# Graph layer: a weight column split of 40 and 44, two head tiles on ScalarE, earlier gathers and an earlier branch

### Which function is being tuned?

```python
# x: 50000 x 128, 25000 edges (src, dst), sorted by dst; H = 4 heads of DH = 32
x_i, x_j = x[dst], x[src]
key   = (x_i @ Wk + bk).reshape(-1, H, DH)
msg   = (x_j @ Wm + bm).reshape(-1, H, DH)
query = (x_j @ Wq + bq).reshape(-1, H, DH) / sqrt(DH)
scores = sum(query * key, axis=2)
e     = exp(scores - segment_max(scores, src)[src])      # softmax over edges of one src
alpha = e / segment_sum(e, src)[src] * count(src)[src]   # 1 where src occurs once
out   = segment_sum(msg * alpha, dst)                    # N x 128
h     = out @ W1 + b1
h     = relu((h - mean(h, 0)) * rsqrt(var(h, 0) + eps) * gamma + beta)
y     = layernorm(x + h @ W2 + b2)
```

### What was edited?

- The two lists are loaded by two queues (SyncE and ScalarE), the first 96 rows without waiting for the fill of the tile; ScalarE converts the source list.
- The source list is turned by TensorE during the order test, and `indexed`, which releases the gathers, is given at the end of the branch on the order. Marks, the other two lists and the count for the late branch are put between the first stages of the sort.
- `SENT` falls from 27 to 20: GpSimd scatters 40 columns where it had 54, TensorE gets 44 where it had 30. VectorE makes one mask a turn (`tile_hit`), from which ScalarE makes the shares of two heads; VectorE makes the other two.
- GpSimd builds a third of the selection matrix `sel`; VectorE copies the rest later, and clears `sc` later.
- TensorE reads `late` and branches ahead of the sums, with the code of the sums in both branches. All three pieces of the first edge group come ahead of the rest row on VectorE.

```diff
-SENT = 27
+SENT = 20
...
+        def load_list(eng, a, edges_, done):
+            eng.dma_start(raw[0:LIST, a:a + SORT],
+                          edges_[0:LIST * SORT].rearrange("(p n) -> p n", p=LIST)).then_inc(done, 16)
+            eng.wait_ge(raw_clear, 1)
+            eng.dma_start(raw[LIST:LP, a:a + SORT],
+                          edges_[LIST * SORT:LP * SORT].rearrange("(p n) -> p n", p=LP - LIST)).then_inc(done, 16)
+            eng.dma_start(raw[LP:LP + 1, a:a + E - LP * SORT],
+                          edges_[LP * SORT:E].rearrange("(p n) -> p n", p=1)).then_inc(done, 16)
...
-            sp.wait_ge(raw_clear, 1)
-            for a, edges_ in ((0, dst), (SORT, src)):
...
+            load_list(sp, 0, dst, dst_in)
...
+            load_list(act, SORT, src, src_in)
+            act.wait_ge(src_in, 48)
+            act.activation(pay, raw[:, SORT:2 * SORT], ACT.Identity).then_inc(pay_made, 1)
...
+            for i, (a, t) in enumerate(placed):
+                act.wait_ge(hit_made, i + 1)
+                if i >= 2:
+                    act.wait_ge(spread_used, i - 1)
+                for h in range(H // 2, H):
+                    ins = act.activation(shares[:, i % 2, h * TILES:(h + 1) * TILES], tile_hit[:, i % 2, :],
+                                         ACT.Identity, scale=weight[:, a, t, h:h + 1])
+                ins.then_inc(act_spread, 1)
...
+            dve.wait_ge(turned, 1)
+            index(src_i, 1, N - 1.0)
             dve.wait_ge(order_dve, 2)
...
             with dve.Else():
+                dve.sem_inc(sorted_keys, 1)
+                dve.sem_inc(indexed, 1)
                 dve.sem_inc(dve_step, step.local - before)
-            dve.sem_inc(sorted_keys, 1)
...
-            dve.wait_ge(turned, 1)
-            for m, (dest, top) in enumerate(((dst_i, N - 1.0), (src_i, N - 1.0), (out_i, 2.0 * SKIP))):
...
-            dve.sem_inc(indexed, 1)
...
-            v = sort(va, vb, 2)
+            v = sort(va, vb, 2, (same_before, same_behind, count_late, keep_late))
...
             for i, (a, t) in enumerate(placed):
                 if i >= 2:
+                    dve.wait_ge(act_spread, i - 1)
                     dve.wait_ge(spread_used, i - 1)
+                dve.tensor_scalar(tile_hit[:, i % 2, :], cols[:, 0:TILES], place[:, 1, a, t:t + 1], None,
+                                  ALU.is_equal).then_inc(hit_made, 1)
                 dve.tensor_scalar(spot[:, i % 2, :], cols[:, 0:P], place[:, 0, a, t:t + 1], None, ALU.is_equal)
-                for h in range(H):
+                for h in range(H // 2):
...
-            first_edges(0)
+            for j in range(len(first_z)):
+                first_edges(j)
             step(dve.tensor_scalar(rest_row[:, 0:D], restw[0:1, :], -1.0, None, ALU.mult))
...
             for i in range(len(placed)):
                 pe.wait_ge(spread_made, i + 1)
+                pe.wait_ge(act_spread, i + 1)
...
             pe.wait_ge(mx_kept, SHADE)
             pe.wait_ge(m_kept, SHADE)
-            turn_weights(0)
...
             late = pe.value_load(late_i[0:1, 0:1], min_val=0, max_val=ROWS)
...
             with pe.If(late > 0):
+                sums_turns()
                 rests()
...
             with pe.Else():
+                sums_turns()
                 rests()
```

More of the change, by code:

```diff
@@ L29 @@
 LP = E // SORT
+LIST = 96
 CN = 14
@@ L186, in build @@
         spot = zring[:, 3, 0:2 * P].rearrange("p (i n) -> p i n", i=2)
+        tile_hit = zring[:, 3, 2 * P:2 * P + 2 * TILES].rearrange("p (i n) -> p i n", i=2)
         pair = lambda t, a: t[:, a:a + 2, :].rearrange("p a n -> p (a n)")
@@ L204, in build @@
         pace = {n: sem(f"pace_{n}") for n in ("pool", "act", "dve", "pe")}
-        lists_in, weights_in, biases_in = sem("lists_in"), sem("weights_in"), sem("biases_in")
+        dst_in, src_in, weights_in, biases_in = sem("dst_in"), sem("src_in"), sem("weights_in"), sem("biases_in")
+        pay_made, marked = sem("pay_made"), sem("marked")
         consts = sem("consts")
@@ L230, in build @@
         spread_made, spread_used, laid_added = sem("spread_made"), sem("spread_used"), sem("laid_added")
+        hit_made, act_spread = sem("hit_made"), sem("act_spread")
         a_out, a_all = sem("a_out"), sem("a_all")
@@ L364, in _ @@
             sp.dma_start(alpha_d.rearrange("(p t) h -> p (t h)", p=P), gs[:, :]).then_inc(ones_out, 16)
-            sp.wait_ge(indexed, 1)
+            sp.wait_ge(marked, 1)
             sp.dma_start(same_d.rearrange("(p n) -> p n", p=P), same16).then_inc(marks_out, 16)
@@ L491, in _ @@
             step(pool.iota(col_i[:, :], [[1, SORT]], base=0, channel_multiplier=0))
-            step(pool.memset(sel[:, :], 1.0))
+            own = sel[0:32, :]
+            step(pool.memset(own, 1.0))
             step.settle()
[L494 to L501, removed]
+            step(pool.affine_select(out=own, in_=own, compare_op=ALU.is_ge, fill=0.0, base=0,
+                                    pattern=[[1, GW]], channel_multiplier=-DH))
+            step.settle()
+            step(pool.affine_select(out=own, in_=own, compare_op=ALU.is_ge, fill=0.0, base=DH - 1,
+                                    pattern=[[-1, GW]], channel_multiplier=DH))
+            step.settle()
             pool.sem_inc(consts2, 1)
@@ L793, in sign, with sort, ended_stage @@
                 return b, a
-            def sort(a, b, n):
+            def sort(a, b, n, between=()):
+                stage_no = [0]
+                def ended_stage():
+                    stage_no[0] += 1
+                    if stage_no[0] % 2 and stage_no[0] // 2 < len(between):
+                        between[stage_no[0] // 2]()
                 tmp = t1[:, 0:n * SORT]
@@ L799, in sort @@
                     a, b = mirror(a, b, 2 ** (k - 1))
+                    ended_stage()
                     for j in range(k - 2, -1, -1):
                         a, b = exchange(a, b, 2 ** j)
+                        ended_stage()
                 for k in range(9, 16):
@@ L886, in neighbour @@
                 step.settle()
-            step(dve.memset(raw, N))
+            step(dve.memset(raw[LIST:P, :], N))
             step.settle()
@@ L900, in _, with index @@
             step(dve.tensor_scalar(signs[:, 0:1], sign_i[:, 1:2], -2.0, 1.0, ALU.mult, ALU.add))
-            dve.wait_ge(lists_in, 64)
+            dve.wait_ge(dst_in, 48)
             key1 = t2
             step(dve.tensor_copy(key, raw[:, 0:SORT]))
-            step(dve.tensor_scalar(key1, raw[:, 0:SORT], 1.0, None, ALU.add))
-            step(dve.tensor_copy(pay, raw[:, SORT:2 * SORT]))
             step.settle()
+            def index(dest, m, top):
+                psv = PS[m][:, 0:2 * P].rearrange("p (c t) -> p c t", c=2)[:, :, 0:SR]
+                step(dve.tensor_scalar(dest[:, :].rearrange("p (t c) -> p c t", c=2), psv, top, None, ALU.min))
             dve.sem_inc(order_pe, 1)
-            step(dve.tensor_tensor(t1[:, 1:SORT], key1[:, 1:SORT], key1[:, 0:SORT - 1], ALU.is_lt))
+            step(dve.tensor_tensor(t1[:, 1:SORT], key[:, 1:SORT], key[:, 0:SORT - 1], ALU.is_lt))
             dve.wait_ge(order_dve, 1)
-            step(dve.tensor_tensor(t1[:, 0:1], key1[:, 0:1], PS[0][:, 0:1], ALU.is_lt))
+            step(dve.tensor_tensor(t1[:, 0:1], key[:, 0:1], PS[0][:, 0:1], ALU.is_lt))
             step.settle()
@@ L915, in _ @@
             dve.sem_inc(order_pe, 1)
+            step(dve.tensor_scalar(key1, key, 1.0, None, ALU.add))
+            dve.wait_ge(turned, 1)
+            index(src_i, 1, N - 1.0)
             dve.wait_ge(order_dve, 2)
@@ L930, in _ @@
                 step.settle()
+                dve.sem_inc(sorted_keys, 1)
+                dve.wait_ge(turned, 2)
+                index(src_i, 1, N - 1.0)
+                step.settle()
+                dve.sem_inc(indexed, 1)
             with dve.Else():
+                dve.sem_inc(sorted_keys, 1)
+                dve.sem_inc(indexed, 1)
                 dve.sem_inc(dve_step, step.local - before)
-            dve.sem_inc(sorted_keys, 1)
-            step(dve.tensor_tensor(same1[:, 1:SORT], key1[:, 1:SORT], key1[:, 0:SORT - 1], ALU.is_equal))
@@ L936, in _ @@
[L936 to L945, removed]
@@ L946, in _ @@
-            step(dve.scalar_tensor_tensor(out_at, same1[:, 1:SORT + 1], float(SKIP), key, ALU.mult, ALU.add))
-            step.settle()
-            dve.sem_inc(marks, 1)
-            dve.wait_ge(turned, 1)
-            for m, (dest, top) in enumerate(((dst_i, N - 1.0), (src_i, N - 1.0), (out_i, 2.0 * SKIP))):
-                psv = PS[m][:, 0:2 * P].rearrange("p (c t) -> p c t", c=2)[:, :, 0:SR]
-                step(dve.tensor_scalar(dest[:, :].rearrange("p (t c) -> p c t", c=2), psv, top, None, ALU.min))
@@ L953, in _ @@
-            step.settle()
-            dve.sem_inc(indexed, 1)
-            dve.wait_ge(consts2, 1)
[L957 to L970, removed]
+            out_at = dd
+            def same_before():
```

(75 more changed lines are left out.)

### What did one profiled run look like?

One profiled execution on the slowest core, in us unless ns is written; L12 is line 12 of the kernel. 1 busy time (PEld: TensorE's weight loads), 2 busy tenths in 40 slices (PEclk: granted clock), 3 DMA queues, 4 the chain that ended last, 5 costly groups with the idle time before them and its releaser, 6 DMA issues. The chain is left out here.

```text
span 876.5 us, 7934 instructions
## 1 busy us (share of the span) xinstructions
PE 562.2 (64%) x1992; PEld 323.9 (37%) x1992; DVE 580.3 (66%) x1694; ACT 286.5 (33%) x505; POOL 622.5 (71%) x673
## 2 busy tenths in 40 slices
PE   0255555546767876676994367875787877878641
PEld 0123222224444544443441233433545545544310
DVE  2799999993111011058893499895279999999983
ACT  0122122211111111112100125665256766766652
POOL 6577777777777776775777576653777777777773
PEclk9975555556665565556997589998889999999975
DMA  1344444434121211234500255643379999999962
GB/s 47 103 134 142 167 135 170 139 129 136 51 54 51 55 52 48 51 98 163 212 2 2 48 144 165 186 140 131 127 252 360 413 366 398 376 373 383 371 209 98
DMA packets 47983, 146.36 MB, mean 167 GB/s; under 512 B 17375, under 2 KB 25288, under 8 KB 47929
## 3 DMA queue, kind: packets, MB, share of 16 engines
q1 hardware_dynamic: 21992, 67.84, 22.6%
q10 hardware_dynamic: 7632, 47.71, 13.8%
q0 software_dynamic: 18304, 30.22, 12.4%
HBM read 84.73 MB, written 64.87 MB: 171 GB/s over the span
## 5 line engine op out<-in xcount | busy, mean ns | idle before, releaser
L607 POOL DMA_INDIRECT z_d<-big,out_i x196 | 192.5, 982 | 69.9 <-issue 58.3
L509 POOL DMA_INDIRECT rows<-in_x,src_i x189 | 191.5, 1013 | 68.8 <-issue 57.0
L509 POOL DMA_INDIRECT rows<-in_x,pair_i x126 | 119.0, 944 | 42.3 <-issue 42.3
L1481 PE MATMUL ps<-ident,rows 128*128 128x128 f32 x322 | 69.5, 382 | 99.7 <-DMA rows<-in_x,src_i 60.2
L1481 PEld LDWEIGHTS ps<-ident,rows 128*128 128x128 f32 x322 | 54.6, 198 | 141.1 <-DMA rows<-in_x,src_i 69.0
L736 ACT ACTIVATE room<-room,lnsm 128x128 f32<-128x128 f32 x208 | 82.4, 480 | 2.2 <-DVE lnsm L1450 2.2
L1442 DVE TENSOR_TENSOR room<-room,ps 128x512 f32<-128x512 f32 (+1 forms) x92 | 51.3, 614 | 31.3 <-PE ps L1747 31.3
L1288 DVE SCALAR_TENSOR_TENSOR ringB<-ps,bkc,zring 128x896 f32<-128x896 f32 x12 | 13.8, 1150 | 84.2 <-PE ps L1477 84.2
L1476 PE MATMUL ps<-ringA,wm 128*128 128x512 f32 x56 | 53.3, 1052 | 25.1 <-ACT ringA L620 22.6
L569 POOL DMA_INDIRECT alpha_d<-gs,back_i x54 | 52.7, 975 | 23.5 <-issue 23.5
L1747 PE MATMUL ps<-rows,ident 128*128 128x512 f32 (+1 forms) x114 | 58.1, 599 | 15.7 <-DMA rows<-z_d 15.7
(11 more groups left out here) (327 smaller groups left out, 1105.4 us busy)
## 6 DMA issues: line engine op xcount, KB each, us to landing
z_d<-zring ACTq DMA_DIRECT2D x24, 896.0 KB, 3.7
room<-in_x SPq DMA_DIRECT2D x22, 896.0 KB, 8.0
y<-room ACTq DMA_DIRECT2D x22, 896.0 KB, 8.1
rows<-z_d SPq DMA_DIRECT2D x14, 896.0 KB, 9.0
ringB<-z_d SPq DMA_DIRECT2D x7, 896.0 KB, 9.1
zring<-z_d SPq DMA_DIRECT2D x6, 896.0 KB, 12.4
room<-last_d SPq DMA_DIRECT2D x21, 224.0 KB, 3.5
zring<-in_x SPq DMA_DIRECT2D x5, 896.0 KB, 6.5
```

What stands on the lines that cost most here:

```text
L509: pool.indirect_dma_start(out=rows[:, slot, k * D:(k + 1) * D], out_offset=None, in_=x[:, :], in_offset=column(table, t + k)).then_inc(don ...
L607: pool.indirect_dma_start(out=z_d[:, :], out_offset=column(out_i, (GROUPS - 1 - s) * U + k), in_=group(big, GROUPS - 1 - s)[:, k * D:(k + ...
L1481: last = pe.transpose(out[:, k * P:(k + 1) * P], data[:, k * P:(k + 1) * P], ident[:, :])
```

### What were the times without the change?

| what | value |
|---|---|
| time, median of 3 runs | 880.83 us (880.41 to 881.34) |
| the profiled execution, its own time | 878.27 us |
| its span in the profile | 876.5 us |
| busy: GpSimd / VectorE / TensorE / ScalarE | 622.5 / 580.3 / 562.2 / 286.5 us |
| GpSimd gathers by source list, x189 | 191.5 us busy, 1013 ns each |
| GpSimd gathers for pairs, x126 | 119.0 us busy, 944 ns each |
| GpSimd weight columns, x54 | 52.7 us busy, 975 ns each |
| GpSimd row writes, x196 | 192.5 us busy, 982 ns each |

### Did it help?

Change in run time: -1.1%.

The changed kernel takes 870.27 us (median of 4 runs, 868.01 to 872.59) for 880.62 us before (now 4 runs, 877.47 to 881.34): ratio 0.9889, interval 0.9854 to 0.9925, so 1.1% faster by the ratio, and 10.35 us between the medians. The profiled executions are closer together than the medians (870.82 for 878.27 us, spans 869.0 and 876.5), so an account of the two traces has 7.5 us to explain and not 10.35.

A forecast was written before the change was run, and what follows sets the result against it. GpSimd was taken to set the pace where the change acts, with TensorE's columns becoming the limit in the column stage; 8 + 5 - 1 + 2 = 14 us of gain made 866.5 us, between 857 and 874.

The forecast's parts named there:

- 8 us from the start: From list loading to GpSimd's gathers: they start at about 20 instead of 27.35, VectorE's sort 7 to 10 us sooner; 8 us gained.
- 5 from the columns: Weight columns: fourteen fewer give GpSimd back 18 us, but TensorE's 44 turns take 66 us, ending near 480; about 5 gained.
- 1 for a branch: TensorE's branch, now read ahead of the sums, may show there and cost 1 us.
- 2 at the end: Row writes: start about 1.4 us sooner, 1.86 us gap mostly goes; together 2.5 us, partly returned by the later rest row.
- GpSimd sets the pace: Gathers, weight columns and row writes: starting the gathers earlier should move everything behind them, if VectorE's tables come earlier too.
- Turns of 2.7 us at a lower clock: TensorE's weight columns, handed over three engines: 44 turns take 119 us, time about 915 us; chance of slower 0.05.

### Why was the prediction right, and where its sum was off?

The main cause of the 10.35 us is the earlier start of GpSimd's gathers, at 15.99 us for 27.35. With that start alone held back to 29.83, even 2.5 us later than before the change, the kernel took 881.62 us, the time of the kernel before. So all the rest of the change is worth these 2.5 us at most. About half of it is the shape in which each list is loaded: with 97 rows in one transfer again, on two queues and behind the fill, the gathers started at 21.36 and the kernel took 875.94 us, 5.67 more than with 96 and 1. The other 6.0 us of the earlier start, from 27.35 to 21.36, were there without it: before, the gathers stood 6.8 us behind the end of the branch on the edges' order, behind the marks and the bounds of three lists, and now they start at its end. In that run the branch began 1.6 us sooner than before the change and took 2.3 us longer.

The forecast was 866.5 us (857 to 874), as 8 us from the start + 5 from the columns - 1 for a branch + 2 at the end = 14 us of gain. In the two traces the same places gave 8.4 us up to the first weight column, -0.5 in the columns, -0.1 up to the batch norm's root, +0.8 up to the last write and -1.2 behind it, 7.5 us in all. Point by point:

- *GpSimd sets the pace, so an earlier gather moves everything behind it, if the tables follow.* Right. The tables followed to within 0.8 us. (The wait of 3.2 us that the forecast put to the pair tables stands in the middle of the pair gathers, at 350.09, and no releaser is named for it; the first pair gather, at 206.06, waited 1.31 us. After the change it is 3.24 us, so nothing hung on it.)
- *The gathers start at about 20, and 8 us come of it.* The 8 was met by luck, for its parts were not right. The lists came 6.5 us (VectorE's) and 9 us (ScalarE's) sooner and not 2 to 3. Some 2.3 us of that were lost again, because VectorE stood in the branch on the edges' order for 6.32 us and not for 3.99. With the 6.8 us of marks and bounds out of the way, the start moved 11.36 us. Of that, 8.42 us reached the weights. 0.8 us went at the pair tables. 2.35 us went to a new wait of GpSimd for TensorE, which had been late on the last two message groups: its granted clock there was 0.52 of full, almost all at the lower level of 1.2 GHz, for 0.73 before, and the second group's two 512-column matmuls together took 2.07 us for 1.13. Why the clock was lower there after the change was not tried.

The windows from the release of the pair gathers to the second group's end, before and after (columns: us, then busy us of PE, PEld, DVE, ACT and POOL with instruction counts, granted clock, DMA share, GB/s):

```profile
203.50:216.00 12.50, 7.52 (x22) 4.12 (x22) 4.24 (x28) 3.74 (x4) 8.49 (x9) 0.73 0.57 196
```

```profile
193.00:206.00 13.00, 9.92 (x22) 5.23 (x22) 5.77 (x30) 3.04 (x4) 8.09 (x9) 0.52 0.50 182
```

- *TensorE's 44 columns become the limit, and 5 of GpSimd's 18 us are left.* This is the step that failed, by size. The limit was named rightly and a turn was 1.53 us for 1.5 forecast. But 44 turns behind a start at 415.88 end at 483.3, 73.4 us after GpSimd's first column, and 54 columns had taken 72.9 from there to the first addition. The forecast set the turns' end near 480 and so lost sight of 3 us: 1.9 in the start and 1.4 in the turns. Nor does its 5 follow from its own 480: the first addition before, at 491.25, less the 8 us of the start is 483.25, only 3 us later. The measured size is -0.5 us in the traces, and the kernel took 870.47 us with 54 and 30 columns put back and 870.27 without. With 48 and 36 it took 864.35: the split had a gain in it, and 40 and 44 overshoots.
- *TensorE's branch may show ahead of the sums, 1 us.* It did not. TensorE waited there 3.0 us for VectorE, which splits the weights into bf16 parts.
- *The end gives 2.5 us, partly returned.* The first write gained 1.34 us more than the batch norm's root, the second write another 1.14; 1.6 was given back by the eighth, which waited 1.75 us because the rest row now comes behind all three pieces of the first edge group. What is left at the last write is 0.8 us for 2 forecast. The last stretch, from the last write to the end, was 15.5 us for 14.3, so at the end of the span nothing of the term is left; 14.7 to 15.7 us is what all six traces with the change show there. Nothing in the change explains it and no run tried it.
- *Turns of 2.7 us at a lower clock make it slower, some 915 us.* The price was near and the condition did not last. One early turn took 2.62 us while the granted clock was 0.56; from 421 us on the clock was 1.00 and a turn took 1.5 us. (By the forecast's own start near 414, 44 turns of 2.7 us end at 533 and not at 491, which makes about 920 us and not 915.)

ScalarE's two head tiles changed little: with VectorE building all four, a turn was 1.59 us for 1.53, but TensorE's first turn started 2 us sooner, since it need not wait for ScalarE's last message; 872.78 us in one run, too close to 870.27 to tell apart.

The row count agrees with the Trainium skill, page "DMA: Bandwidth & Descriptors", section "Why a DMA increments its semaphore by 16 and not by 1": a transfer runs on the largest number of engines up to 16 that divides its outermost dimension on both sides. By that rule 97 rows, a prime, run on one engine and 96 on sixteen. The traces agree in the rate: 20 to 26 GB/s with 97 rows, up to 328 GB/s with 96. The same page, "Issuing engines are not separate DMA queues", says that a second queue saves only issue time, which the source list at 13.32 us on two queues, for 12.94 on one, agrees with.

What stays open: why a whole execution can be 3 us over or under its kernel's median. The stretch from the first addition to the batch norm's root was 113 to 118 us long in the traces, longer where TensorE's granted clock was below 1.00 in its second ten us; this was seen and not tried. Open too is the 2.4 us between two semaphore increments that stand one behind the other in the branch at the start; they lie on the path to the gathers.

### What carries over to other kernels?

When two engines share one job, write each side's line from its own start to the point where both are joined, and put the split where the two lines meet: a side that was made 17 us shorter gave nothing, because the other became as long. Look at the outermost size of small transfers that a whole stage waits for: a tail row split off gave about half of this gain. An earlier start of the engine that sets the pace is worth its full time only while its partners keep up; here 11.4 us became 8.4.

### What did the runs show of the hardware that was not expected?

- Lists of 97 rows of 1 KB moved from memory at 20 to 26 GB/s, on one queue and on two; two transfers of 96 of these rows, at once on two queues, at up to 328 GB/s.
- Code behind a branch cost TensorE 1.45 us from its last input to its first matmul; with the branch taken earlier, 0.05 us.
- VectorE stood idle for 3.99 us over a branch with one semaphore increment in the part taken, and for 6.32 us over one with three; the second increment came 2.4 us behind the first. What makes the difference was not tried.
